# Edge groups of 8 instead of 16, and gather rings of 16 tiles instead of 32, in a graph and expert kernel

### Which function is being tuned?

```python
xn = layernorm(x)                                  # 6250 x 256
h = einsum('nd,od->no', xn, W)
out = segment_sum(edge_weight[:, None] * h[dst], src, num_segments=6250)
x = x + out
x = x + expert_layer(layernorm(x))                 # top 2 of 16 experts
```

### What does the change do?

`RG` goes from 16 to 8, which makes `KR`, `KG`, the number of scatters and the least number of groups per window twice as large and each scattered row half as long. `GR` goes from 32 to 16, so `PR` goes from 16 to 8 and `HALF` from 16 to 8. Two scratch areas are laid out so that the longer `passed` fits, and `number` gets a wait for the gathers that read the indices it overwrites.

```diff
--- before.py
+++ after.py
@@ -59,7 +59,7 @@
     COLS = CT * NC
     assert P * COLS >= NE > (P - 1) * COLS
     RESTE = NE - (P - 1) * COLS
-    RG = 16
+    RG = 8
 
     SP_ = 32
     KR = SP_ // RG
@@ -74,7 +74,7 @@
     TWO = 2 * P
     LEAST = 4 * P // RG
     NBATCH = CT // TB
-    GR = 32
+    GR = 16
     TT = -(-(-(-NE // P) + 4 * NW + 1) // GR) * GR
     TBLK = -(-TT // P)
     GROWS = TT * (P // RG)
@@ -213,9 +213,10 @@
         recs_at = place_at
         passed = again(KG, NC, NW + 1)
         delta = again(NC, NW + 1)
-        place_at = recs_at
+        deltas_end, place_at = place_at, recs_at
         recs = again(NC * KG, 2 * RG).rearrange("p (c k) (f s) -> p c k f s", c=NC, f=2)
         rec_rows = again(TBLK, P // RG, 2 * RG).rearrange("p b g (f s) -> p b g f s", f=2)
+        place_at = max(place_at, deltas_end)
         step = again(NC, NW + 1)
         gpos = again(NW, NC)
         iota_rows = again(1, 2 * P).rearrange("p o r -> p (o r)").bitcast(bf16).rearrange("p (r b) -> p r b", b=2)
@@ -810,6 +811,9 @@
                 v = nc.vector
 
                 def number(i, h):
+
+                    if not (isinstance(i, int) and i == 0):
+                        await_turn(dve, pair_in, i, PR, -PR // 2 * (1 - h))
                     v.tensor_copy(ix[:, h * HALF:(h + 1) * HALF], dst_i[:, ds(i * GR + h * HALF, HALF)]).then_inc(ix_set, 1)
 
                 def body(i):
```

### Where does the old version spend its time?

The page is one execution under the profiler, slowest core; times in us unless marked ns, Lnnn a source line. Parts: engine busy times, 40 slices in busy tenths (PEclk is TensorE's granted clock), DMA queues, the critical chain, the costliest instruction groups (busy, mean ns, idle before and its releaser), DMA issues. The chain is left out here.

```text
span 2065.7 us, 33322 instructions
## 1 busy us (share of the span) xinstructions
PE 1474.4 (71%) x7822; PEld 1162.7 (56%) x7823; DVE 978.9 (47%) x2239; ACT 507.9 (25%) x1490; POOL 1155.5 (56%) x1156
## 2 busy tenths in 40 slices
PE   7007777477777777777777777777259999989954
PEld 4006777444544545454454545545149999988843
DVE  8999999533233333323333232333563333333347
ACT  4633101100010101010010100101544544434455
POOL 1002444377777777777777777777215554544425
PEclk9558999778788888778888788888679999999987
DMA  5102000033333333333333333333632222243366
GB/s 174 36 19 73 6 5 5 28 104 104 104 104 104 103 103 104 104 104 104 104 104 104 103 103 103 104 104 104 159 122 90 71 82 90 94 154 113 107 192 206
DMA packets 107296, 201.62 MB, mean 98 GB/s; under 512 B 19972, under 2 KB 68731, under 8 KB 107128
## 3 DMA queue, kind: packets, MB, share of 16 engines
q0 software_dynamic: 52672, 139.93, 23.0%
q1 hardware_dynamic: 43384, 46.50, 6.8%
q10 hardware_dynamic: 11200, 14.68, 2.2%
HBM read 165.17 MB, written 35.86 MB: 97 GB/s over the span
## 5 line engine op out<-in xcount | busy, mean ns | idle before, releaser
L804 POOL DMA_INDIRECT hbuf<-xn_rows,ix x832 | 797.9, 959 | 273.0 <-issue 235.3
L847 PE MATMUL bank<-hbuf,picks 128*128 x2032 | 656.3, 464 | 274.6 <-SPq L792 274.0
L847 PEld LDWEIGHTS bank<-hbuf,picks 128*128 128x128 f32 x2032 | 416.9, 224 | 493.8 <-issue 439.1
L830 DVE TENSOR_SCALAR picks<-iota_two,marks 128x256 f32<-128x256 f32 x832 | 336.4, 447 | 697.5 <-PE bank L847 682.9
L376 POOL DMA_INDIRECT edge_groups<-work,dest_i x56 | 92.8, 1657 | 290.9 <-DVE work L584 278.1
L718 PE MATMUL bank<-work 128*128 128x192 bf16 x1568 | 146.5, 250 | 138.5 <-DVE work L577 138.5
L913 ACT ACTIVATE agg<-bank 128x256 f32<-128x256 f32 x49 | 18.8, 383 | 865.5 <-PE bank L847 865.5
L1311 PEld LDWEIGHTS bank<-rowsT,w_sb 128*128 128x128 f32 x1744 | 212.2, 193 | 28.8 <-issue 24.1
L1311 PE MATMUL bank<-rowsT,w_sb 128*128 128x128 f32 x1744 | 215.5, 277 | 17.8 <-issue 17.8
L718 PEld LDWEIGHTS bank<-work 128*128 128x128 bf16 x1568 | 134.6, 98 | 143.8 <-issue 143.0
L1321 PE MATMUL bank<-w_sb,hT 128*128 128x256 f32 x872 | 206.9, 380 | 0.0
(11 more groups left out here) (247 smaller groups left out, 1312.5 us busy)
## 6 DMA issues: line engine op xcount, KB each, us to landing
w_sb<-in_L_ffn_w_dram ACTq DMA_DIRECT2D x28, 512.0 KB, 4.9
hbuf<-xn_rows,ix POOLq DMA_INDIRECT x832, 2.8
xn_rows<-xn SPq DMA_DIRECT2D x11, 896.0 KB, 4.0
x<-in_x_dram SPq DMA_DIRECT2D x6, 896.0 KB, 11.0
ya<-expert_out SPq DMA_DIRECT2D x6, 896.0 KB, 5.7
yb<-expert_out SPq DMA_DIRECT2D x6, 896.0 KB, 7.7
out_dram<-o SPq DMA_DIRECT2D x7, 512.0 KB, 3.2
xn_rows<-x SPq DMA_DIRECT2D x3, 896.0 KB, 4.0
```

The source lines that it names most:

```text
L804: pool.indirect_dma_start(hbuf[:, 1 + j, k, :], None, xn_dram, bass.IndirectOffsetOnAxis(ap=ix[:, 2 * j + k:2 * j + k + 1], axis=0)).then_ ...
L830: s = v.tensor_scalar(picks[:, j % 2, k, :], iota_two[:], marks[:, 0, 2 * j + k:2 * j + k + 1], marks[:, 1, 2 * j + k:2 * j + k + 1], ALU. ...
L847: m = nc.tensor.matmul(bk[q][:, 0:D], picks[:, j, k, q * P:(q + 1) * P], hbuf[:, ds(place + j, 1), k, :].rearrange("p s d -> p (s d)"), st ...
```

### How long did it take before?

| what | value |
|---|---|
| median of 3 runs | 2068.46 us (2067.32 to 2069.07) |
| profiled execution, its own time | 2067.79 us |
| its span | 2065.7 us |
| granted TensorE clock, mean | 0.847 |
| PE busy | 1474.4 us, 71% |
| DVE busy | 978.9 us, 47% |
| POOL busy | 1155.5 us, 56% |
| ACT busy | 507.9 us, 25% |

### Faster or slower?

Change in run time: +4.8%.

| what | before | after |
|---|---|---|
| median | 2068.92 us (8 runs) | 2168.64 us (8 runs, 2162.65 to 2170.28) |
| span of the profiled execution | 2065.7 us | 2164.7 us |
| ratio after to before | | 1.0479, 95% interval 1.0468 to 1.049 |
| granted TensorE clock, mean of the span | 0.847 | 0.817 |

The kernel is 4.8% slower, by 99.7 us.

The account below looks back on a forecast made before the run. The prediction took POOL to set the pace of the gather stage. Its terms, 2068 - 20 + 10 + 6 + 118, gave 2182 us, or 2162 us with 800 gathers; it took 2165 us, range 2080 to 2225 us.

Parts of the forecast that it names:

- POOL bounds the gather stage: Gather stage: POOL sets the pace with 832 gathers at 1.26 us a tile, or 2.5 us a pair.
- Stalls for `ix` at the ends of windows: Gather stage: index-copy slack falls from 13.7 to 3.6 us; POOL stalls about 2.4 us at each of 49 windows, 118 us.
- Fewer gathers: Gather stage: in rings of 16 the gathers fall from 832 to 816, perhaps 800, saving 20 us, at most 40.
- The 21 tiles that were to disappear: Gather list: half-size groups need fewer padding edges, so 2,744 edges or 21 tiles go.
- Longer sorting: Sorting: `destinations` on twice the columns costs an estimated 6 us, the last scatters about 10 us more.
- the doubled scatters: Sorting: scatters go from 56 to 112; eight take about 15.7 us, inside the 16.1 us between reductions, so they hide.
- The sum: Whole kernel: 2068 - 20 + 10 + 6 + 118 = 2182 us, or 2162 us with 800 gathers; 2165 us taken.

### Why was the prediction right, and where its terms were off?

The main cause: in rings of 16 tiles VectorE fills half of the index tile only four pairs ahead of the gathers, right after it has passed the pair that TensorE must have used. At each end of a window TensorE gives its pairs back late, and POOL, which sets the pace of the stage, has no indices. Its wait for them rose from 25.2 to 144.7 us. With the two index copies placed two pairs earlier, and all else as changed (the rings, the groups, the row buffer, the added wait in `number`), the wait was 34.8 us and the kernel took 2068.2 us in place of 2168.6; before it was 2068.9.

Point by point:

- **POOL bounds the gather stage.** Right. A gather took 1.26 us from start to start before and after, and the time followed POOL's waits in the kernels that were run, but for one piece: with groups of 8 alone POOL's waits were those of before, and the stage still ended 10 us later than its last gather explains, behind the DMA engines.
- **Stalls for `ix` at the ends of windows: 2.4 us on average over 49 windows, 118 us.** The mechanism was right, and the size 12 us too large. The wait grew by 119.5 us; but 45 more of the steps between gathers became such waits, and each of them would have taken 0.30 us anyway, 13.5 us together, so POOL lost 106 us. The 118 us was meant as such a net loss too, so that it is 2.2 us a window that was measured. Apart from the one at the start of the stage, 44 waits were longer than a usual step, and the longest was 4.7 us, 4.4 us net, where 5.0 was foreseen. With rings of 16 alone the kernel took 2182.7 us, 113.8 us more.
- **Fewer gathers, 20 to 40 us.** 816 were issued, not 800: 16 x 1.26 = 20 us. The 21 tiles that were to disappear are borne out: TensorE's multiplications of gathered rows fell from 2,032 to 1,992, eight for every four tiles, so 20 tiles. But by the same count (with eight more for each of the 49 windows, whose last quad is multiplied again) the list ends in one of tiles 800 to 803, counted from 0, just past 50 rings of 16, and one more ran.
- **Longer sorting: 6 us in `destinations`, which works on twice the columns, and 10 us in the last scatters.** 6.5 us and 9.7 us. The first is four more products of 0.94 us and a reduction of 5.99 us in place of 3.07. Within a chunk the doubled scatters did hide.
- **The sum.** The first gather starts 16.4 us later, from first to last the gathers take 84.4 us longer (106 - 20 = 86 by the two terms), and 2.9 us less behind the last gather make 97.9 us; the spans differ by 99.0 us. With 816 gathers the prediction's own sum was 114 us more than before, or 2182 us, and with 800 it was 2162 us. It took 2165 us, close to the measured 2168.6 us, and that closeness is luck: the 16 gathers that it mostly counted as saved did run, worth 20 us, and the stalls were 12 us smaller than it had them. The mechanism and the direction were not luck.

Two other readings were tried and fell. A row buffer of 8 pairs, with the indices set as early as before, took 2068.7 us, so that the shorter buffer isn't what costs, although it belongs to the same constant. Groups of 8 alone took 2098.1 us, with a wait for `ix` of 25.3 us, so that the groups don't make POOL wait; their 29 us are 16 us of longer sorting and, for the most part, the 10 us at the end of the gathers that are told below.

The lower clock came with the stalls and is not their source. In one stretch of the gather stage the granted clock was 0.82 before, 0.77 after, 0.75 with rings of 16 alone and 0.82 with the copies earlier. It may add to the loss in turn: a stall leaves TensorE without rows, and its work at the end of a window takes longer at 1.2 GHz (four products of a projection took 2.02 us at one such end before and 1.11 us at another). That this made later stalls longer is not shown, and VectorE's waits at the ends of windows speak against a large share: of those over 4.5 us, the longest was 9.05 us and the mean 7.0 us in the kernel after, 9.95 and 7.9 us in the kernel before.

The doubled scatters only just fit into a chunk because each is slowed there: one took 1.66 us while VectorE built its one-hot matrices, and 0.97 us once VectorE was idle. By the Trainium skill, "SBUF — State Buffer", section "SBUF: two separate sides", GpSimd and VectorE share one pair of ports, which an instruction of VectorE with two SBUF inputs can hold for its whole length against an operation of GpSimd that reads SBUF; the two durations agree with that, but no run here isolated the ports as the reason.

### What carries over to other kernels?

A ring's size often sets more than its buffer: here it also set how far ahead the indices were copied, and that distance, not the buffer, was the slack. When a ring is shortened, measure each gate in pairs of work ahead of the engine that sets the pace, and compare it with the longest time that the consumer holds its slots, not the mean; here moving the copy two pairs ahead cost nothing. And rounding to whole rings decides what a saving in tiles is worth: of some 20 tiles saved, none came off in rings of 32 and 16 in rings of 16.

### What was not expected of the hardware?

The filler tiles at the end of the gathers are slower than real ones. All their indices are zero, so that a tile fetches one row of `xn_rows` 128 times. In the kernel with groups of 8 alone, about 30 of them came last, where before it was about 10: the DMA engines were 0.85 busy at 76 GB/s, where real tiles had 0.36 at 103 GB/s, a gather landed up to 15.2 us after its issue (median 2.8), and the stage ended 10 us later than POOL's own end shows. That the one row is the reason is an inference; no run gave the filler other rows. POOL's instructions say nothing of it, at 0.95 us as ever. The Trainium skill, "Perfetto Trace Analysis", section "DMA Instruction — SWDGE (GPSIMD)", says that the profiled end of such an instruction is the last descriptor written, not the data moved; this trace agrees, with 0.95 us against 2.8 and 15.2 us to landing.

Halving the scattered groups from 128 to 64 bytes a row changed nothing in the time of one scatter (0.97 us with VectorE idle, in both), so that half the group cost twice the scatters.
